# A routed graph layer and an attention layer: a ring of five row tiles for z, an unrolled attention loop, experts split per batch, and the fourth head's score later on TensorE

## The chip, the core and the metric

The kernel runs on one core of a Trainium2 chip. The core has a tensor engine (TensorE: matmuls and transposes into PSUM, which has eight banks of 128 partitions by 512 float32), a vector engine (VectorE, DVE in the profile), a scalar engine (ScalarE, ACT), GpSimd (POOL) and SyncE (SP), which here only issues transfers. Each engine works through its own list of instructions in order; waits on semaphores are the only order between engines. The metric is the device time of one execution, in microseconds. The 0.2% that this measurement can tell from no change are about 5 us.

## What is computed

There are 16 graphs (B) of 512 nodes (N) with 512 features (H). Layer 0 routes each graph to one of four expert matrices, multiplies, aggregates over the adjacency, and normalises over all graphs that took the same expert. Layer 1 is an attention with 16 heads of width 32, whose scores get twice the adjacency as bias. A residual and a layer norm follow each layer.

```python
def layer0(x, adj):
    top1 = argmax(x.mean(axis=1) @ router_w + router_b)          # one expert for each graph
    out = einsum('bnm,bmk->bnk', adj, x @ expert_w[top1])
    mean, var = moments of out over all graphs and nodes of the same expert
    return relu((out - mean[top1]) / sqrt(var[top1] + 1e-5) * gamma[top1] + beta[top1])
def layer1(x, adj):
    a = (q @ k.T) * H ** -0.5 + 2 * adj                          # for each graph and head
    p = softmax(a)                                               # rows of zeros give 0
    return concat(p @ v) @ Wo.T
x1 = layernorm(x + layer0(x, adj))
return layernorm(x1 + layer1(x1, adj))
```

## The kernel before, in words

All large products run as three float32r products of a high and a low part: a tile is copied to its high part (mostly by ACT, line 771), and VectorE subtracts that from the original to get the low part (line 963 and others). Where a row of the profile says "bank<-...", it is such a product or a transpose into a PSUM bank.

**Layer 0** (the first 390 us) goes over the graphs, one turn of a hardware loop for each. For a graph TensorE makes four z tiles (x transposed times adjacency, line 526, 48 matmuls) and four out tiles (z times the selected expert, line 543, 48 matmuls). Between the first and the second z tile it also makes a small product that yields the router's scores (line 551), for which VectorE multiplies the summed x by the four router columns (`score`, line 989) into an SBUF tile. VectorE then picks the expert (`pick`, lines 992 to 1006). Before the loop all four experts are split into high and low parts: ACT copies (`expert_high`, line 815), and POOL (line 433) and VectorE (`expert_low`, line 1010) subtract. Per graph ACT copies the high and the low part of the picked expert (`pick_expert`, line 783) to `w_sel`. At the end of layer 0 the four attention weights are split in the same way (`weight_high` on ACT, `weight_low` on VectorE, lines 844 and 1061), beside the chain of small operations for the normalisation. The results of layer 0 go to DRAM and come back in layer 1.

**Layer 1** takes one batch (graph) after another, in 16 slots of `batch`; a slot is one row tile of 128 queries for one group of four heads. All five engines have such a `batch`, and their order is written out by hand. In slot s TensorE makes the four score products of the slot after (line 621; three first, the fourth by `next_scores((3,))`, line 719, since it reuses the bank of the first), half of a dense product (q, k, v or output, line 606), in even slots the V products of the two slots before (`weigh_v`, line 636), the four probability transposes (line 652), and the other half of the dense product. Every fourth slot it spreads the inverse row sums by a transpose (`spread_recip`, line 644), which POOL has prepared from VectorE's inverse (line 470). VectorE adds the adjacency to each score and takes row maxima (`bias_and_max`, line 1177), ACT takes the exponentials (line 891) and copies most transposes out of PSUM.

The rows `z` (four tiles of 128 by 512) carry two things in turn: the residual and output of batch b-1 and the input x plus layer 0's y of batch b+1. What is done when is set by tables of slots at the top of the file:

```python
O_STEPS  : slot of output product of tile t      {1: 0, 2: 1, 3: 2, 5: 3}
O_NORMED : VectorE normalises, POOL stores it    {3: 0, 4: 1, 5: 2, 7: 3}
X_LOADS  : POOL loads x tile t of batch b+1      {4: 0, 5: 1, 6: 2, 8: 3}   # line 48
Y_STEPS  : y transposed, VectorE adds x and y    {5: 0, 6: 1, 7: 2, 8: 3}   # add_y, line 1149
XT_EARLY, XT_MIDDLE = {8: 0, 9: 1}, {9: 2, 10: 3}    # transposes of the normalised x1
```

`load_x` (line 479) writes the place of output tile t and so waits for its store (`store_out`, line 477). The normalised x1 goes to DRAM after slot 9 in one transfer (`spill_x1`, line 376) and comes back as the residual after slot 13 in one (`load_x1`, line 380). Also on SP: the packing of k and q for the score products (line 373) and the next batch's adjacency, one tile in each of slots 12 to 15 (line 358). Batches 0 and 15 are written out; batches 1 to 14 are seven turns of a loop of two batches:

```python
def iterations(eng, body):                       # line 305
    body(0, 0, True, False)
    with eng.Fori(0, B // 2 - 1) as i:
        body(i * 2 + 1, 1, False, False)
        body(i * 2 + 2, 0, False, False)
    body(B - 1, 1, False, True)
```

## Time and profile before

| what | value |
|---|---|
| three timed runs | 2426.78, 2429.72, 2431.78 us; median 2429.72 |
| the profiled execution | 2437.01 us; span from first to last instruction 2435.4 us |
| TensorE | busy 2191.6 us (90%), mean granted clock 0.948 |
| VectorE, ScalarE, GpSimd | busy 1565.0 (64%), 1614.9 (66%), 317.0 us (13%) |
| transfers | 297.77 MB, mean 122 GB/s |

How to read it: the profiled execution took 0.3% more than the median of the timed ones, so terms are added up against it. Busy shares are means over the whole span; what an engine did in one stretch is read from the views by window. Matmul ends are modelled, and a TensorE that is shown busy may be running at half its clock; the granted clock stands beside it (1.00 is 2.4 GHz, 0.50 is 1.2 GHz). "idle before <- X" names what ended an engine's idle time; "issue" means that the trace shows nothing it waited for.

### The profile page before, as it was taken

The numbers are of one execution on the slowest core, as the hardware profiler recorded it, in microseconds if no ns is written. First come the engines' busy times: TensorE is split into PE (matmuls) and PEld (weight loads), VectorE is DVE, ScalarE is ACT, GpSimd is POOL, SyncE is SP. The second block draws the span as 40 slices with busy tenths as digits, with TensorE's granted clock in tenths as the row PEclk, the third lists the DMA queues.
The fourth block names the chain that finished last, engine by engine and source line by source line (L and its number), as shares of the span: only waits on it lengthen the run. The fifth ranks groups of instructions, "written<-read, shape, count | busy, mean of one in ns | idle before, by whom it ended". The sixth has DMA issues, their size and how long they took to land.

```text
span 2435.4 us, 48543 instructions
## 1 busy us (share of the span) xinstructions
PE 2191.6 (90%) x14627; PEld 1737.5 (71%) x14627; DVE 1565.0 (64%) x3998; ACT 1614.9 (66%) x3529; POOL 317.0 (13%) x662
## 2 busy tenths in 40 slices
PE   5999996799898889888988898889899988989896
PEld 4888885577776677677766676777677766777774
DVE  6667766367666566656665657575757675757575
ACT  4554553578676668676766676677767776767675
POOL 2000001011111111101110202020202020202011
PEclk8999998899999999999999999999999998999999
DMA  6444342868585758575858586667667676666672
GB/s 240 140 155 152 123 139 104 113 95 154 96 148 94 133 95 149 99 133 104 141 103 138 106 134 110 123 106 137 106 123 121 114 131 110 120 108 123 111 107 55
DMA packets 147523, 297.77 MB, mean 122 GB/s; under 512 B 12978, under 2 KB 13010, under 8 KB 147154
## 3 DMA queue, kind: packets, MB, share of 16 engines
q1 hardware_dynamic: 135954, 256.96, 56.5%
q0 software_dynamic: 11328, 37.76, 5.9%
q8 instruction: 131, 2.15, 0.5%
q14 instruction: 110, 0.90, 0.2%
HBM read 110.12 MB, written 50.33 MB: 66 GB/s over the span
## 4 chain that ended last, share of the span: by engine, by line
PE 55%; issue 21%; DMA 14%; DVE 6%; ACT 1%; POOL 1%; SPq 0%; DVEq 0%; POOLq 0%; ACTq 0%
PE bank L606 22%; PE bank L652 15%; PE bank L636 8%; PE bank L621 7%; DMA z<-in_x_dram 6%; DMA out_dram<-z 4%; DMA adj_sb<-in_adj_dram 3%; DVE prob L1177 2%; PE bank L586 1%; DVE st_ln L1136 1%; PE bank L644 1%; DVE z L1149 1%; DMA qp<-stage_q 1%; ACT prob L891 1%; PE bank L578 0%
## 5 line engine op out<-in xcount | busy, mean ns | idle before, releaser
L1177 DVE CUSTOM_DVE_ANT_0 prob<-bank,adj_sb 128x512 f32<-128x512 f32 x1024 | 657.2, 685 | 140.5 <-PE bank L621 120.1
L891 ACT ACTIVATE prob<-prob,neg_max 128x512 f32<-128x512 f32 x1024 | 730.9, 722 | 14.7 <-DVE neg_max L1186 11.3
L771 ACT ACTIVATE probT<-bank 128x512 f32<-128x512 f32 x832 | 461.5, 593 | 361.5 <-PE bank L652 357.8
L652 PE MATMUL bank<-ident,prob 128*128 128x128 f32 x4096 | 565.4, 283 | 5.0 <-ACT probT L771 5.0
L652 PEld LDWEIGHTS bank<-ident,prob 128*128 128x128 f32 x4096 | 489.1, 145 | 107.9 <-issue 55.3
L621 PE MATMUL bank<-kp,qp 128*128 128x512 f32 x1024 | 359.4, 433 | 99.9 <-DVE row_max L1177 48.9
L1191 DVE COPY probT<-bank 128x512 f32<-128x512 f32 x192 | 131.9, 687 | 295.9 <-PE bank L652 249.7
L621 PEld LDWEIGHTS bank<-kp,qp 128*128 128x128 f32 x1024 | 180.8, 195 | 140.5 <-DVE row_max L1177 67.7
L636 PE MATMUL bank<-probT,v 128*32 128x256 f32 x4096 | 249.6, 384 | 0.5 <-issue 0.5
L606 PE MATMUL bank<-xT,wkT 128*128 128x512 f32 x768 | 211.5, 413 | 2.7 <-DVE z L1149 2.7
L606 PE MATMUL bank<-woT,oT 128*128 128x512 f32 x768 | 204.2, 402 | 0.0
L606 PE MATMUL bank<-wvT,xT 128*128 128x512 f32 x768 | 202.9, 407 | 1.2 <-ACT v L771 1.2
L891 ACT ACTIVATION_READ_ACCUMULATOR prob<-prob,neg_max 128x1 f32 x1024 | 203.6, 199 | 0.0
L606 PE MATMUL bank<-xT,wqT 128*128 128x512 f32 x768 | 201.6, 398 | 0.0
L526 PE MATMUL bank<-adjT,x_part 128*128 128x512 f32 x768 | 185.0, 397 | 13.9 <-DVE adjT L976 13.9
L636 PEld LDWEIGHTS bank<-probT,v 128*32 128x32 f32 x4096 | 120.9, 110 | 105.1 <-issue 40.0
L543 PE MATMUL bank<-zT,w_sel 128*128 128x512 f32 x768 | 179.7, 394 | 4.7 <-ACT w_sel L771 4.7
L526 PEld LDWEIGHTS bank<-adjT,x_part 128*128 128x128 f32 x768 | 145.4, 191 | 44.5 <-issue 13.8
L543 PEld LDWEIGHTS bank<-zT,w_sel 128*128 128x128 f32 x768 | 146.0, 190 | 35.8 <-ACT w_sel L771 5.1
L606 PEld LDWEIGHTS bank<-xT,wkT 128*128 128x128 f32 x768 | 146.3, 197 | 32.7 <-DVE z L1149 3.1
L606 PEld LDWEIGHTS bank<-wvT,xT 128*128 128x128 f32 x768 | 144.7, 196 | 29.8 <-ACT v L771 1.4
L606 PEld LDWEIGHTS bank<-woT,oT 128*128 128x128 f32 x768 | 140.9, 190 | 28.4 <-DVE oT L963 0.4
(114 smaller groups left out, 2140.4 us busy)
## 6 DMA issues: line engine op xcount, KB each, us to landing
kp<-stage_k SPq DMA_DIRECT2D x256, 256.0 KB, 6.6
qp<-stage_q SPq DMA_DIRECT2D x256, 256.0 KB, 7.9
x_raw<-in_x_dram SPq DMA_DIRECT2D x16, 1024.0 KB, 7.1
adj_raw<-in_adj_t_dram SPq DMA_DIRECT2D x16, 1024.0 KB, 9.2
outT_spill<-outT SPq DMA_DIRECT2D x16, 1024.0 KB, 5.3
v<-outT_spill SPq DMA_DIRECT2D x16, 1024.0 KB, 11.3
z<-in_x_dram POOLq DMA_DIRECT2D x64, 256.0 KB, 4.0
adj_sb<-in_adj_dram SPq DMA_DIRECT2D x64, 256.0 KB, 7.9
```

Source lines behind the costliest of these rows:

```text
L526: ins = mm(z_bank[i][:, :], x_part[a][:, mt, i * P:(i + 1) * P], adjT[c][:, mt, :], start=(mt == 0 and n == 0), stop=(mt == NT - 1 and n = ...
L543: ins = mm(ps[:, :], w_sel[a][:, ht, i * P:(i + 1) * P], zT[c][:, ht, :], start=(ht == 0 and n == 0), stop=(ht == NT - 1 and n == 2))
L586: ins = nc.tensor.transpose(ps[:, ht * P:(ht + 1) * P], z[:, t, ht * P:(ht + 1) * P], ident[:, :])
L606: ins = mm(ps[:, :], w, m, start=(t == 0 and n == 0), stop=(t == NT - 1 and n == 2))
L621: mm(s_bank[j][:, :], qp[:, g % 2, j, t * P:(t + 1) * P], kp[:, g % 2, j, :], start=True, stop=True).then_inc(s_ps, 1)
L636: ins = mm(pv_bank[j * HD:(j + 1) * HD, (t - 1) * P:(t + 1) * P], v[:, par, mt, c:c + HD], probT[:, j, mt, :], start=(mt == 0), stop=(mt = ...
L644: ins = nc.tensor.transpose(t_bank[0][:, t * P:(t + 1) * P], recip_wide[:, J * t:J * t + J, :].rearrange("p a d -> p (a d)"), ident[:, :])
L652: ins = nc.tensor.transpose(t_bank[j % 2][:, mt * P:(mt + 1) * P], prob[:, s % 2, j, mt * P:(mt + 1) * P], ident[:, :])
L771: return nc.scalar.activation(dst, src, ACT.Copy, scale=scale)
L891: nc.scalar.activation(prob[:, s % 2, j, :], prob[:, s % 2, j, :], ACT.Exp, scale=2.0, bias=neg_max[:, s % 2, j:j + 1], accum_out=row_sum[ ...
L1177: nc.vector.tensor_tensor_reduce(prob[:, s % 2, j, :], s_bank[j][:, :], adj_sb[:, t, :], 1.0, LOWEST, ALU.add, ALU.max, row_max[:, g % 2, ...
L1191: nc.vector.tensor_copy(probT[:, j, :, s % 2 * P:(s % 2 + 1) * P], by_block(t_bank[j % 2])).then_inc(pT_dve, 1)
```

## The change

Four things are changed together.

1. z gets a fifth row tile, and x1 and residual tiles follow each other round the ring of five (`x1_tile`, `residual_tile`). `load_x` of tile t now waits for the store of tile t-1 (tile 0 for the spill and transposes of the x1 before), and its slots are 2, 4, 5 and 6. x1 is spilled and reloaded in four transfers of a tile each.
2. The attention loop is written out: all 16 batches stand one after the other in every engine's program, and counts that were registers become constants.
3. The experts stay in SBUF as they are. Per graph ACT copies the picked one to the high part of `w_sel`, and VectorE subtracts for the low part (`sel_low`); POOL has no part in it. The router's products are written to two PSUM banks. The attention weights come one after the other through one buffer and are split in batches 1 to 4 of layer 0 (five turns of that loop are written out on ACT and VectorE).
4. In each slot of layer 1 the fourth head's score product stands behind the V product and the transposes of heads 0 and 1.

The diff, cut to its core:

```diff
-X_LOADS = {s + 1: i for s, i in O_NORMED.items()}
+X_LOADS = {2: 0, 4: 1, 5: 2, 6: 3}
+def x1_tile(b, t):
+    return (NT * (2 * b - 2) + t) % (NT + 1)
+def residual_tile(b, t):
+    return (NT * (2 * b + 1) + t) % (NT + 1)
...
-            w_exp = [sb(l0, f"w_exp{p}", [P, E, NT, H], F32R) for p in range(2)]
-            raw = [sb(l0, f"w_raw{i}", [P, NT, H]) for i in range(4)]
+            expert = sb(l0, "expert", [P, E, NT, H])
+            w_raw = sb(l0, "w_raw", [P, NT, H])
...
-            z = sb(l1, "z", [P, NT, H])
+            z = sb(l1, "z", [P, NT + 1, H])
...
+        product_bank = bank[6:8]
...
-        def iterations(eng, body):
-            body(0, 0, True, False)
-            with eng.Fori(0, B // 2 - 1) as i:
-                body(i * 2 + 1, 1, False, False)
-                body(i * 2 + 2, 0, False, False)
-            body(B - 1, 1, False, True)
+        def iterations(body):
+            for b in range(B):
+                body(b, b % 2, b == 0, b == B - 1)
...
# SyncE
             def spill_x1(b):
                 wait_apart(sp, x1_done, NT * b + NT)
-                sp.dma_start(rows(x1_dram, b), z[:, :, :]).then_inc(x1_spilled, 16)
+                for t in range(NT):
+                    sp.dma_start(row_tile(x1_dram, b, t), z[:, x1_tile(b, t), :]).then_inc(x1_spilled, 16)
             def load_x1(b, last):
-                if last:
-                    for t in range(NT):
-                        wait_apart(sp, out_stored[t], 16 * b)
-                else:
-                    wait_apart(sp, x1_spilled, 16 * (b + 2))
-                    wait_apart(sp, xT_ps, NT * (b + 2))
-                sp.dma_start(z[:, :, :], rows(x1_dram, b)).then_inc(x1_back, 16)
+                sp.wait_ge(x1_spilled, 64 * (b + 1 if last else b + 2))
+                sp.wait_ge(xT_ps, NT * (b + 1 if last else b + 2))
+                for t in range(NT):
+                    if t == 0 or last:
+                        need(sp, out_stored[NT - 1 if t == 0 else t - 1], 16 * b)
+                    sp.dma_start(z[:, residual_tile(b, t), :], row_tile(x1_dram, b, t)).then_inc(x1_back, 16)
...
# GpSimd
-            for e, tiles in ((0, slice(0, NT)), (1, slice(0, NT)), (3, slice(NT // 2, NT))):
-                pool.wait_ge(experts_hi, e + 1)
-                nc.gpsimd.tensor_tensor(w_exp[1][:, e, tiles, :], raw[e][:, tiles, :], ...
-            pool.wait_ge(experts_lo, E + 1)
+            pool.wait_ge(outT_ps, NT)
             for i, w in enumerate((WkT, WqT, WvT, WoT)):
-                pool.dma_start(raw[i][:, :, :], w.rearrange("(t p) n -> p t n", p=P)).then_inc(raw_in[i], 16)
+                need(pool, w_lo, i)
+                pool.dma_start(w_raw[:, :, :], w.rearrange("(t p) n -> p t n", p=P)).then_inc(raw_in, 16)
...
             def load_x(b, t, first):
-                if first and t == 0:
-                    wait_apart(pool, x1_spilled, 16)
-                    wait_apart(pool, xT_ps, NT)
-                if not first:
-                    wait_apart(pool, out_stored[t], 16 * (b - 1))
-                pool.dma_start(z[:, t, :], row_tile(x, b, t)).then_inc(x1_x_in[t], 16)
+                if t == 0:
+                    pool.wait_ge(x1_spilled, 64 * b)
+                    pool.wait_ge(xT_ps, NT * b)
+                else:
+                    need(pool, out_stored[t - 1], 16 * (b - 1))
+                pool.dma_start(z[:, x1_tile(b, t), :], row_tile(x, b, t)).then_inc(x1_x_in[t], 16)
...
# TensorE, in batch
-                    next_scores((3,))
                     if s > 0 and s % 2 == 0:
                         weigh_v(b, s - 1, par)
...
                     prob_transpose(b, s, 0)
                     t_bank_freed(1, b, s)
                     prob_transpose(b, s, 1)
+                    next_scores((3,))
...
# ScalarE
-                src = f32(w_exp[part][:, bass.ds(pick_expert.no, 1), :, :]).rearrange("p o t n -> p (o t) n")
-                copy(w_sel[part][:, :, :], src).then_inc(sel_lo if part else sel_hi, 1)
+                copy(w_sel[0][:, :, :],
+                     expert[:, bass.ds(no, 1), :, :].rearrange("p o t n -> p (o t) n")).then_inc(sel_hi, 1)
...
             batch0(0)
-            with act.Fori(1, B - 1) as b:
+            for b in range(1, 5):
                 batch0(b)
+                weight_high(b - 1)
+            with act.Fori(5, B - 1) as b:
+                batch0(b)
...
# VectorE
-                    nc.vector.tensor_tensor_reduce(x_rw[:, e % 2, :], x_sum[:, :], rw[:, e, :], ...
+                    nc.vector.tensor_tensor_reduce(product_bank[e % 2][:, :], x_sum[:, :], rw[:, e, :], ...
...
+            def sel_low(b):
+                wait_apart(dve, route, 5 * b + 4)
+                no = dve.value_load(index8[0:1, 0:1], min_val=0, max_val=E - 1)
+                dve.wait_ge(sel_hi, b + 1)
+                tt(w_sel[1][:, :, :], expert[:, bass.ds(no, 1), :, :].rearrange("p o t n -> p (o t) n"),
+                   f32(w_sel[0][:, :, :]), ALU.subtract).then_inc(sel_lo, 1)
...
             sum_x(0)
-            z_low(0, (0,))
             dve.wait_ge(router_in, 16 * 2)
             score(0)
-            z_low(0, (1,))
+            z_low(0, (0,))
             pick(0)
-            expert_low(2, slice(0, NT))
-            z_low(0, (2,))
-            expert_low(3, slice(0, NT // 2))
+            z_low(0, (1, 2))
+            for e in range(E):
+                dve.wait_ge(experts_in[e], 16)
+            sel_low(0)
             z_low(0, (3,))
...
                 keep_stats(b)
-                z_low(b + 1)
+                z_low(b + 1, (0,))
+                sel_low(b + 1)
+                z_low(b + 1, (1, 2, 3))
...
             batch0(0)
+            for b in range(1, 5):
+                batch0(b)
+                weight_low(b - 1)
+            with dve.Fori(5, B - 1) as b:
+                batch0(b)
```

Elsewhere the tiles of z are addressed through `x1_tile` and `residual_tile`, the counts of `x1_spilled` and `x1_back` are four times as large, and `pick` also waits for `sel_hi`.

## Rows read from the trace of the kernel before

**Rows 1.** The page, part 1: busy time of each engine, share of the span, instructions.
```profile
PE 2191.6 (90%) x14627; PEld 1737.5 (71%) x14627; DVE 1565.0 (64%) x3998; ACT 1614.9 (66%) x3529; POOL 317.0 (13%) x662
```

**Rows 2.** Busy time by window, layer 0: length, busy us (instructions), clock, transfers.
```profile
200.00:300.00 100.00, 100.00 (x444) 81.68 (x444) 72.75 (x142) 53.38 (x55) 0.00 (x0) 1.00 0.37 126
```

**Rows 3.** The same by window, layer 1: PE, PEld, DVE, ACT, POOL, clock, DMA share, GB/s.
```profile
506.67:527.87 21.20, 17.76 (x115) 14.26 (x115) 13.25 (x34) 12.42 (x29) 0.79 (x2) 0.92 0.64 122
622.18:646.79 24.61, 18.90 (x115) 15.17 (x115) 13.36 (x34) 11.89 (x27) 1.43 (x3) 0.86 0.56 112
1625.31:1650.14 24.83, 19.47 (x115) 15.56 (x114) 13.36 (x34) 11.89 (x27) 1.42 (x3) 0.79 0.56 111
2252.76:2278.45 25.69, 19.22 (x116) 15.42 (x115) 13.36 (x34) 11.89 (x27) 1.42 (x3) 0.80 0.56 108
...
1610.66:1625.31 14.65, 13.56 (x107) 10.77 (x107) 12.75 (x34) 11.88 (x28) 5.66 (x12) 1.00 0.81 133
1676.76:1690.06 13.30, 13.30 (x101) 10.65 (x101) 7.99 (x26) 10.19 (x27) 1.72 (x4) 1.00 1.06 206
796.11:819.75 23.64, 16.04 (x102) 12.41 (x101) 8.58 (x26) 10.31 (x27) 1.72 (x4) 0.78 0.92 170
1799.90:1821.70 21.80, 16.49 (x111) 12.35 (x110) 9.29 (x29) 10.68 (x27) 1.72 (x4) 0.84 0.96 173
2049.34:2072.77 23.43, 15.74 (x101) 12.29 (x100) 8.57 (x26) 10.12 (x27) 1.71 (x4) 0.78 0.91 168
...
1690.06:1706.70 16.64, 14.76 (x97) 11.37 (x96) 8.82 (x23) 10.69 (x25) 0.00 (x0) 0.90 0.91 170
```

**Rows 4.** The waits: who waited for whom, us in total, times, longest.
```profile
DVE z L1149 <- DMA z<-in_x_dram: 132.5, 21, 9.2
...
PE bank L621 <- DVE row_max L1177: 48.9, 48, 2.2
PE bank L621 <- issue: 41.9, 6, 7.7
...
DVE prob L1177 <- DMA adj_sb<-in_adj_dram: 14.8, 12, 2.8
```

**Rows 5.** Order of time, batch 9, slots 5 to 9 (last row batch 14): start, length.
```profile
1607.37 0.55 POOL L477 DMA_DIRECT2D out_dram<-z  x1 [0.99 <-DVE z L1142]
...
1616.18 0.62 POOL L485 DMA_DIRECT2D z<-in_x_dram  x1 [6.89 <-DMA out_dram<-z]
...
1629.53 0.63 POOL L485 DMA_DIRECT2D z<-in_x_dram  x1 [4.85 <-DMA out_dram<-z]
...
1636.64 0.69 DVE L1149 TENSOR_TENSOR z<-bank,z 128x512 f32<-128x512 f32 x1 [7.54 <-DMA z<-in_x_dram]
...
1637.39 1.12 PE L586 MATMUL bank<-ident,z 128*128 128x128 f32 x4 [4.28 <-DVE z L1149]
...
2232.68 0.69 DVE L1149 TENSOR_TENSOR z<-bank,z 128x512 f32<-128x512 f32 x1 [4.29 <-DMA z<-in_x_dram]
```

**Rows 6.** Order of time, batch 9, slots 4 to 6, around spread, scores and transposes.
```profile
1595.11 1.05 POOL L470 TENSOR_TENSOR recip_wide<-inv_sum,zeros_inv 128x512 f32<-128x512 f32 x1 [3.29 <-DVE zeros_inv L1201]
...
1596.48 0.60 PE L644 MATMUL bank<-ident,recip_wide 128*128 128x128 f32 x4
...
1608.20 0.94 PE L621 MATMUL bank<-kp,qp 128*128 128x512 f32 x3
...
1610.87 0.69 DVE L1177 CUSTOM_DVE_ANT_0 prob<-bank,adj_sb 128x512 f32<-128x512 f32 x1
...
1612.52 1.09 PE L652 MATMUL bank<-ident,prob 128*128 128x128 f32 x8
```

**Rows 7.** The start of layer 0 in order of time, then two groups by line.
```profile
27.33 0.19 PE L551 MATMUL bank<-score_part,inv_n 128*1 128x4 f32 x2 [8.76 <-DVE score_part L989]
...
42.36 11.89 PE L543 MATMUL bank<-zT,w_sel 128*128 128x512 f32 x39 [4.71 <-ACT w_sel L771]
...
L771 ACT ACTIVATE w_sel<-w_exp 128x2048 fp32r x32 | 61.1, 1911 | 39.6 <-DVE onehot_row L1005 37.3 <-issue 2.3
...
L1069 DVE TENSOR_TENSOR wkT<-w_raw,wkT 128x2048 fp32r<-128x2048 f32 x1 | 2.3, 2294 | 0.1
```

More of the change, by code:

```diff
@@ L153, in gnn_program @@
         with ExitStack() as l1:
-            wT = {m: [sb(l1, f"w{m}T{p}", [P, NT, H], F32R) for p in range(2)] for m in "kqvo"}
             kp = sb(l1, "kp", [P, 2, J, N], F32R)
@@ L186, in gnn_program @@
         experts_in = [sem(f"experts_in{e}") for e in range(E)]
-        experts_hi = sem("experts_hi")
-        experts_lo = sem("experts_lo")
-        raw_in = [sem(f"raw_in{i}") for i in range(4)]
+        raw_in = sem("raw_in")
         adj_in = sem("adj_in")
@@ L411, in batch @@
                         load_x1(b, last)
-            iterations(sp, batch)
+            iterations(batch)
             for t in range(NT):
@@ L798, in z_and_expert @@
                 z_high(b, 0)
-                pick_expert(b, 0)
-                z_high(b, 1)
-                pick_expert(b, 1)
-                z_high(b, 2)
-                z_high(b, 3)
+                pick_expert(b)
+                for t in range(1, NT):
+                    z_high(b, t)
             def copy_outT(b, tiles=range(NT)):
@@ L950, in batch @@
                             relu_yT(b + 1, t, 1 - par)
-            iterations(act, batch)
+            iterations(batch)
             copy_recip(B - 1, G - 1)
@@ L985, in score @@
                 need(dve, score_ps, b)
+                need(dve, route, 5 * b)
                 wait_apart(dve, x_added, 3 * b + 3)
@@ L1089, in _ @@
             link(nc.vector.reciprocal(inv_cnt[:, :], inv_cnt[:, :]))
-            weight_low(0)
-            out_stats(B - 1, 0)
-            weight_low(1)
-            for i in range(1, NT):
+            for i in range(NT):
                 out_stats(B - 1, i)
@@ L1135, in norm_stats @@
                 dve.wait_ge(sum_sem, NT * b + t + 1)
-                nc.vector.bn_stats(st_ln[:, which, t % 2, :], z[:, t, :]).then_inc(st_sem, 1)
+                tile = (residual_tile if which else x1_tile)(b, t)
+                nc.vector.bn_stats(st_ln[:, which, t % 2, :], z[:, tile, :]).then_inc(st_sem, 1)
                 wait_apart(dve, st_sem, NT * b + t + 1)
@@ L1141, in normalise @@
                 dve.wait_ge(rstd_sem, NT * b + t + 1)
-                nc.vector.tensor_scalar(z[:, t, :], z[:, t, :], mv_ln[:, which, t % 2, 0:1],
+                tile = (residual_tile if which else x1_tile)(b, t)
+                nc.vector.tensor_scalar(z[:, tile, :], z[:, tile, :], mv_ln[:, which, t % 2, 0:1],
                                         rstd[:, which, t % 2, 0:1], ALU.subtract, ALU.mult).then_inc(done_sem, 1)
```

86 lines of the change are left out of this document (31 added, 55 removed).

## The prediction

> **What bounds the kernel now.** I read the page first, then busy time by stretch, then the waits, then the order of time around the two largest waits. The page [rows 1] shows TensorE busy for 90% of the span. So the question is where the other tenth lies, and what TensorE does at a low clock. In layer 0 a stretch of 100 us holds 100 us of TensorE and 73 of VectorE [rows 2]: TensorE bounds it, and only its first 43 us have gaps. In the attention I cut the time at each V product (line 636, one for two slots). Two slots without a disturbance take 13.30 us, all of it TensorE at full clock ([rows 3], the stretch from 1676.76). Three kinds of stretch are longer, and together they are the prize.
>
> First, slots 8 and 9 take about 25 us in place of 13 to 16, fourteen times (batches 1 to 14), and 21.20 us in batch 0. Second, six times the step from slot 14 to slot 0 takes 21.8 to 23.6 us (first and last shown). Third, slots 0 and 1 of some batches are longer, up to 16.64 us.
>
> The waits [rows 4] give each a name: VectorE's sum of y waits for x rows (132.5 us), TensorE waits six times for nothing the trace shows (41.9 us), VectorE waits for rows of adj (14.8 us), and TensorE's fourth score waits for VectorE's first maximum (48.9 us).
>
> The order of time [rows 5] shows how the first comes about. x tile 3 can be requested only at 1629.53, after the output store that used the same z rows; the sum that needs it runs at 1636.64 after 7.54 us of waiting; behind it, in VectorE's order, stands all score work, and TensorE stops for 4.28 us and then works at a low clock.
>
> **The sum, part by part.** The profiled execution took 2437.0 us (span 2435.4), 0.3% above the median of the three runs, 2429.7. I sum against the former and then take off these 7.3 us.
>
> *Five z tiles.* With the ring, x tile t of the next batch takes the place of residual tile t-1, and tile 0 that of an x1 tile already spilled. POOL's waits for stores at slots 4, 5 and 6 stay where they are (the store at 1607.37, the load behind it at 1616.18), but each load now brings the next tile, so none of what stands behind them on POOL moves. Tile 0 goes to slot 2, where its waits were met a batch earlier and its issue of 0.6 us stands before one reciprocal root that VectorE uses a slot later. The wait at slot 8 goes. Tile 3 is then requested at about 1616.2 and, with the 7.1 us between request and use at 1629.53, lands near 1623.3, some 6 us before VectorE is free for it (1636.64 less 7.54 is 1629.10). So the wait goes whole. What is it worth? TensorE's own stop is 4.28 us; the next wait, for VectorE's maximum, follows from it and is about 1.0 (48.9 us in 48 such waits). The stretch of 24.83 us had a granted clock of 0.79, so 5.2 us of full clock are missing; I estimate that 3.3 of them fall on work and the rest on the stop. Together 8.6, so that 16.2 to 16.4 us remain; that is more than 13.3 because these slots hold four extra transposes and the displaced dense products. Bounds: 5.4 (no clock back) to 11.5 (down to 13.3). With stretches of 24.61 (first) to 25.69 (last) I take 8.6 x 14 = 120, and 21.2 - 16.4 = 4.8 for batch 0. In batch 14 tile 0 is late as well (4.29 us of waiting, the last of [rows 5]), which costs some 5 us with the clock and goes too. Sum: -130, ends -80 and -165.
>
> Spilling and reloading x1 by tile makes four issues out of one on SP, twice a batch. Behind them on SP stand the packing of k and q and the loads of adj; the packing waits for its own staged tiles and the reload is used a batch's third later, so I cost it at nothing; if that cover fails it shows as the wait for adj, below.
>
> *Straight program.* The six long steps at the loop's end average 22.9 us (three of them in [rows 3]: 23.64, 21.80, 23.43); without the jump 13.30. That is 9.6 x 6 = 58 us, of which 41.9 are the stop itself and the rest low clock. The price of straight code is already in the trace: each turn of the loop is two batches long and runs straight through, and TensorE shows no such stop inside one. The Trainium skill (Runtime: NRT & Kernel Launch, Instruction fetch mechanics) says that a taken branch out of the fetched window stalls while sequential fetch stays hidden. By that rule the 58 us come back whole and no new stop appears, which is the sum's own value. Layer 0's short loop jumps as well, without a gap in the 100 us of [rows 2] (that section's condition on the window allows for it). Counts that become constants spare some instructions of the sequencers; while TensorE has no gap they are worth nothing.
>
> Against this, the stops at the loop's end gave the adj loads time. VectorE waited 14.8 us for adj over the nine other batch changes, 1.6 each; six more of them cost +10. Ends 0 and +20 (all six like the worst stretch, 16.64 against 13.3).
>
> *Layer 0.* The start loses TensorE's waits for the router score (8.76 us) and for the selected expert (4.71) [rows 7], since the four splits of experts are no longer ahead of them; copy (1.91, half of what ACT did before) and subtract (2.29) of the one chosen expert come after the first product's last tile, so I keep some: -10, ends 0 and -13.5. Per batch ACT drops a copy and VectorE gains one subtract of 2.29; VectorE has 27 us free in 100, the subtract stands between z tiles 0 and 1, and behind it wait three subtracts which the second product needs only one after the other. I cost it at nothing; if it doesn't fit, 2.29 x 16 = 37 is the end. Four weight splits (the same 2.29 on VectorE, about as much on ACT) move from the end into batches 1 to 4. At the end they stood beside the normalisation chain and saved nothing by going. In the batches they delay the copy that frees TensorE's output bank: +7 in all, ends 0 and +17. The router's 64 products write PSUM in place of SBUF, and no row shows VectorE writing there. The nearest is the score's bias of the same shape, which reads PSUM and takes 0.69 [rows 6]; a quarter more on each, if all of it showed, would be 11, a quarter less gains nothing as TensorE bounds the stage. I take nothing. Layer 0: -3.
>
> *Fourth score later.* At present the score is issued before the V product and the first transposes. For even slots VectorE begins the fourth bias 2.67 us after the three scores start (1608.20 to 1610.87). Moved, the score comes behind V product and transposes (1612.52 plus 1.09, less the 0.3 that they gain), so the bias begins near 1613.8: VectorE, in order, stands still for 2.9 us, and the exponentials on ACT that need all four maxima start later too, after a pair of copies that start earlier. In quiet slots it has that time. In slots 6 and 7 it works 12.75 of 14.65 us, and 12.75 + 2.9 = 15.65: +1.0 a batch. In slot 3 the same order delays the inverse sums by 0.9 us, and the spread on TensorE that needs them has only 0.3 to spare (POOL ends at 1596.16, spread at 1596.48): +0.6. Another +0.2 in slots 8 and 9. Against it, after an adj wait TensorE can do transposes first: -0.5. Together +1.3 x 15 = +20. Ends: -16 (the waits of 1.02 us of [rows 4], one a batch, gone, and nothing added) and +40.
>
> Sum: -130 - 58 + 10 - 3 + 20 = -161, or 2276 on the profiled execution and **2268** at the median.
>
> **Rivals.**
> (a) *The moved score pays.* If VectorE's stillness is covered everywhere, the term is -16 in place of +20: 2232; half-way 2250. For: TensorE waited 48 times for that maximum. Against: the arithmetic above for slots 6 and 7. Chance 0.22.
> (b) *Transfers become the bound.* The batch gets about 11 us shorter with the same bytes, and from slot 14 on the DMA engines are already full (share 1.06 in [rows 3]). Then each of 15 changes costs what the worst did (3.3); that is 50, of which 15 are paid now, so +35 in place of +10: 2293, and with packs late as well some 2308. For: in the worst stretch TensorE fell to a clock of 0.90 after one such wait. Against: the waits for adj are 1.2 us each on the mean (14.8 in 12). Chance 0.16.
> (c) *The load is still late.* The ring gives its place, but the store it waits for now is one that VectorE finishes later; if tile 3 lands 6 us later than reckoned the stop comes back in part, half of 130: 2333. Chance 0.06.
> (d) *Slower.* Straight code four times as long arrives late while the transfers fill the queues. Place: TensorE's and VectorE's next block of instructions. For: the wait of 7 us after each jump is such an arrival. Price: at 7 us plus low clock, 9.6 each time, as now at the jump. It decides from 17 late blocks on beyond the six (161/9.6), one a batch, and with two a batch the time is about 2268 + 32 x 9.6 = 2575. Against: nothing like it inside a turn. By the section of the Trainium skill named above it does not happen at all. Chance 0.03.
> (e) *Nothing done.* One part has no effect on the order (say the stop is not the jump's): -58 and +10 gone, 2316. Chance 0.03.
>
> The forecast itself, 2255 to 2285, has 0.50.
>
> **Numbers.** Forecast 2268. Leaving out (c), (d), (e) and the outer part of (a) and (b), the range is 2230 to 2308. What this measurement can tell from no change is 0.2%, about 5 us (the three runs differ by as much). Only (d) and a sliver of failures ends above that: faster 0.96, same 0.01, slower 0.03.
>
> **What would show it.** Right: no stop of 5 to 8 us without a cause at all; the sum of y no longer waits for x; slots 8 and 9 near 16.5 us at a clock near 1; 13.3 us at each batch change's first half; first product of the selected expert near 32 us in place of 42; slots 6 and 7 slightly longer, with TensorE waiting for VectorE's copies or for the spread. Wrong: slots 8 and 9 above 20 us; TensorE at low clock in every batch; longer waits for adj than 3 us in most batches; layer 0 batches longer than now in the steady part.

## The result and the profile after

The changed kernel takes 2312.6 us (median of four runs, 2309.4 to 2313.6) beside 2430.8 us before (2426.8 to 2432.3): ratio 0.951, interval 0.950 to 0.953. That is 118 us faster, where 161 were forecast (2268, range 2230 to 2308): the direction is right, the gain is 43 us short, and the time lies just above the range. The profiled execution took 2313.6 us, its span is 2311.7 (2435.4 before). Of e1 below, one run of four took 2417.8 us at a granted clock of 0.84 and is left out of its median of 2257.7 us, while the expectations, written earlier, quote 2259.7 with it.

First the page of the changed kernel, part 1, then its waits (us in total, times, longest). They answer to [rows 1] and [rows 4].

```profile
PE 2147.5 (93%) x14627; PEld 1691.8 (73%) x14627; DVE 1588.3 (69%) x4012; ACT 1574.9 (68%) x3509; POOL 306.6 (13%) x659
```

```profile
DVE prob L1166 <- PE bank L620: 385.8, 246, 4.8
...
DVE prob L1166 <- DMA adj_sb<-in_adj_dram: 41.5, 17, 3.9
ACT v L844 <- DMA v<-outT_spill: 40.4, 14, 6.0
...
PE bank L577 <- DVE z L1206: 22.4, 14, 1.6
...
PE bank L620 <- DVE row_max L1166: 14.6, 7, 2.9
```

Two of these stood so in the kernel before:

```profile
DVE prob L1177 <- PE bank L621: 120.1, 91, 3.3
...
ACT v L863 <- DMA v<-outT_spill: 11.3, 8, 1.8
```

Two waits of [rows 4] are gone: VectorE's for x rows (132.5 us) and TensorE's six stops without a cause (41.9 us; three of at most 0.4 us are left). TensorE's wait for the first maximum went from 48.9 to 14.6 us. What grew: VectorE waits 385.8 us for score products (120.1 before), 41.5 us for adj (14.8), and ACT 40.4 us for v (11.3), the 1 MB of layer 0's result for the next batch, which ACT scales and puts through the relu before TensorE transposes it into y. A new row has TensorE waiting 14 times, once a batch, for VectorE's residual sum.

Next, busy time by window for batch 8 of the changed kernel, cut at the V products as in [rows 3] (columns as there): the stretches from slot 2, 4, 6, 8 and 10.

```profile
1386.45:1400.31 13.86, 13.47 (x101) 10.59 (x101) 11.43 (x34) 11.96 (x29) 3.15 (x8) 1.00 0.70 117
1400.31:1414.41 14.10, 13.53 (x101) 10.56 (x100) 10.13 (x29) 11.41 (x27) 4.89 (x10) 1.00 0.58 115
1414.41:1430.46 16.05, 13.81 (x107) 10.72 (x107) 12.03 (x32) 11.43 (x29) 5.61 (x12) 1.00 0.72 119
1430.46:1447.56 17.10, 15.99 (x114) 12.81 (x115) 13.99 (x36) 11.94 (x29) 1.03 (x3) 1.00 0.79 150
1447.56:1461.33 13.77, 13.77 (x106) 11.09 (x105) 8.04 (x24) 10.36 (x26) 1.77 (x4) 1.00 0.01 1
```

Slots 8 and 9 take 17.10 us at full clock, where [rows 3] had 24.83 at 0.79. But slots 6 and 7 take 16.05 in place of 14.65, and TensorE is idle there for 2.2 us of them.

The same cut through all batches gives the table on which the rest of the text leans. Each entry is the mean, over batches 1 to 14, of the time between the starts of two V products in the order of time, in us. The kernels e1 to e12 are described below.

| kernel | 14 to 0 | 0 to 2 | 2 to 4 | 4 to 6 | 6 to 8 | 8 to 10 | 10 to 12 | 12 to 14 | sum |
|---|---|---|---|---|---|---|---|---|---|
| before | 17.33 | 13.93 | 13.40 | 13.73 | 14.89 | 25.14 | 13.74 | 12.88 | 125.0 |
| changed | 13.49 | 14.44 | 14.87 | 14.10 | 16.04 | 17.11 | 13.77 | 12.93 | 116.8 |
| e1 changed, score put back | 13.30 | 14.77 | 14.41 | 13.34 | 14.56 | 16.25 | 13.74 | 12.88 | 113.3 |
| e2 before, score late | 17.12 | 13.47 | 14.09 | 14.38 | 16.41 | 22.92 | 13.76 | 13.07 | 125.2 |
| e3 before, straight | 13.30 | 14.18 | 14.14 | 13.34 | 14.56 | 25.01 | 13.74 | 12.88 | 121.2 |
| e4 changed, loads late | 13.49 | 13.90 | 14.17 | 14.10 | 16.05 | 20.53 | 13.77 | 12.95 | 119.0 |
| e8 e1, score late outside 2 to 7 | 13.46 | 15.92 | 13.89 | 13.35 | 13.62 | 17.12 | 13.76 | 12.95 | 114.1 |
| e9 changed, VectorE reordered | 13.51 | 13.98 | 14.49 | 13.37 | 14.51 | 16.51 | 13.77 | 12.95 | 113.1 |
| e5 e1, adj first | 13.38 | 12.88 | 15.47 | 13.34 | 14.56 | 16.27 | 13.74 | 12.88 | 112.5 |
| e6 e1, relu later | 13.30 | 14.86 | 13.40 | 13.35 | 14.56 | 16.27 | 13.74 | 12.88 | 112.4 |
| e7 e1, adj first and relu later | 13.39 | 12.88 | 13.30 | 13.38 | 14.56 | 16.26 | 13.74 | 12.88 | 110.4 |
| e10 changed, both reliefs | 13.69 | 12.93 | 13.85 | 14.10 | 16.04 | 17.11 | 13.77 | 12.94 | 114.4 |
| e12 e7, score late in slot 8 | 13.39 | 12.88 | 13.30 | 13.37 | 13.63 | 16.54 | 13.73 | 12.88 | 109.7 |

The start of layer 0, in the order of time of the changed kernel, answers to [rows 7]:

```profile
30.91 11.22 PE L542 MATMUL bank<-zT,w_sel 128*128 128x512 f32 x48 [2.74 <-DVE w_sel L995]
```

The first product with the selected expert starts at 30.91, not 42.36.

### The profile page after: what moved, and what is told of

The parts are those of the page before. It is cut to its first block, busy times and chain, and to the rows that moved or that the text cites. A ratio compares the mean times of both kernels' runs of the same rounds, so it can differ in the third digit from the quotient of the medians.

```text
span 2311.7 us, 42446 instructions
## 1 busy us (share of the span) xinstructions
PE 2147.5 (93%) x14627; PEld 1691.8 (73%) x14627; DVE 1588.3 (69%) x4012; ACT 1574.9 (68%) x3509; POOL 306.6 (13%) x659
## 4 chain that ended last, share of the span: by engine, by line
PE 57%; issue 17%; DVE 10%; DMA 9%; ACT 5%; SPq 1%; POOL 1%; ACTq 0%; DVEq 0%; POOLq 0%
PE bank L605 21%; PE bank L651 15%; PE bank L635 9%; PE bank L620 7%; DMA v<-outT_spill 5%; DMA adj_sb<-in_adj_dram 3%; DVE prob L1166 3%; ACT prob L872 2%; PE bank L525 2%; PE bank L542 1%; DVE z L1130 1%; DVE st_ln L1123 1%; DVE z L1206 1%; PE bank L577 1%; DVE recip L1196 1%
## 5 line engine op out<-in xcount | busy, mean ns | idle before, releaser
L1166 DVE CUSTOM_DVE_ANT_0 prob<-bank,adj_sb 128x512 f32<-128x512 f32 x1024 | 663.8, 687 | 429.4 <-PE bank L620 385.8
L770 ACT ACTIVATE probT<-bank 128x512 f32<-128x512 f32 x832 | 456.7, 589 | 252.9 <-PE bank L651 252.7
L651 PE MATMUL bank<-ident,prob 128*128 128x128 f32 x4096 | 550.9, 278 | 32.8 <-ACT probT L770 32.5
L651 PEld LDWEIGHTS bank<-ident,prob 128*128 128x128 f32 x4096 | 467.5, 142 | 148.4 <-ACT probT L770 55.5
L620 PE MATMUL bank<-kp,qp 128*128 128x512 f32 x1024 | 365.1, 438 | 24.7 <-DVE row_max L1166 14.6
L605 PE MATMUL bank<-wvT,xT 128*128 128x512 f32 x768 | 196.6, 399 | 6.7 <-DVE xT L944 5.6
L605 PE MATMUL bank<-xT,wkT 128*128 128x512 f32 x768 | 199.5, 396 | 0.0
L872 ACT ACTIVATION_READ_ACCUMULATOR prob<-prob,neg_max 128x1 f32 x1024 | 197.8, 193 | 0.0
L525 PE MATMUL bank<-adjT,x_part 128*128 128x512 f32 x768 | 184.1, 396 | 13.3 <-DVE adjT L957 13.3
L525 PEld LDWEIGHTS bank<-adjT,x_part 128*128 128x128 f32 x768 | 144.5, 190 | 43.5 <-issue 13.3
```

The source lines that it names most:

```text
L525: ins = mm(z_bank[i][:, :], x_part[a][:, mt, i * P:(i + 1) * P], adjT[c][:, mt, :], start=(mt == 0 and n == 0), stop=(mt == NT - 1 and n = ...
L605: ins = mm(ps[:, :], w, m, start=(t == 0 and n == 0), stop=(t == NT - 1 and n == 2))
L620: mm(s_bank[j][:, :], qp[:, g % 2, j, t * P:(t + 1) * P], kp[:, g % 2, j, :], start=True, stop=True).then_inc(s_ps, 1)
L651: ins = nc.tensor.transpose(t_bank[j % 2][:, mt * P:(mt + 1) * P], prob[:, s % 2, j, mt * P:(mt + 1) * P], ident[:, :])
L770: return nc.scalar.activation(dst, src, ACT.Copy, scale=scale)
L872: nc.scalar.activation(prob[:, s % 2, j, :], prob[:, s % 2, j, :], ACT.Exp, scale=2.0, bias=neg_max[:, s % 2, j:j + 1], accum_out=row_sum[ ...
```

## The experiments

Every kernel here computes the whole result. Times are medians, ratios are to the kernel before (2430.8 to 2431.3 in these series).

### e1 to e4: the parts one by one

**e1, the score put back.** In the changed kernel, TensorE's `batch`:

```diff
+                    next_scores((3,))
                     if s > 0 and s % 2 == 0:
                         weigh_v(b, s - 1, par)
...
                     prob_transpose(b, s, 1)
-                    next_scores((3,))
```

> The changed kernel (2312.6 us) with one part undone: the fourth head's score is issued ahead of the V product and the first transposes again. Theory (the moved score is the term of the sum that was too small: the V-product intervals of slots 2 to 10 grew by 0.6 + 0.7 + 1.4 + 0.7 = 3.4 us a batch, 51 us over 15 batches): 2260 to 2275, since a shorter batch gives some 5 us back to the waits for adj; VectorE's bias then waits for the score about 120 us in all in place of 386. Rival A (the score costs what the prediction said, +20, and transfers make the rest): 2293. Rival B (the moved score pays and the transfers are the whole miss): 2313 or more.

2257.7 us, ratio 0.929 (0.926 to 0.931): 54.9 us faster than the changed kernel, 2 us more than the theory's range. Both rivals fall. The table shows where: 0.46 in slots 2 and 3 (0.55 where no transfer is late: e10 against e7), 0.76, 1.48 and 0.86 in the next three stretches, and 0.2 at the batch change. Its waits:

```profile
DVE prob L1166 <- PE bank L620: 120.1, 103, 3.3
...
ACT v L844 <- DMA v<-outT_spill: 64.4, 14, 7.1
...
PE bank L620 <- DVE row_max L1166: 43.9, 42, 2.6
...
DVE prob L1166 <- DMA adj_sb<-in_adj_dram: 31.6, 17, 3.2
```

The wait for the first maximum, which the moved score was to spare, is back with 43.9 us, and the kernel is faster all the same.

**e2, the late score alone**, the same lines moved the other way in the kernel before.

> The kernel before (2430.8 us) with the moved score alone. Theory: the slots 2 to 7 grow by about 2.7 us a batch as in the changed kernel, and slots 8 and 9, which wait for x, start later by as much without making it good: +30 to +45, 2460 to 2475. Rival A (+1.3 a batch): 2450. Rival B (the 48 waits for the first maximum go, nothing is added): 2415.

2444.0 us, ratio 1.006 (1.004 to 1.008): 13 us slower. The sign is right, the size is not; it is below both the theory and rival A. The table shows why: the stretches from slot 2 to 8 grow by 2.9 us, but slots 8 and 9 give 2.2 back. There VectorE stood waiting for x in any case. Its wait and slots 8 and 9 of batch 9 (columns as in [rows 3], which has this stretch at 24.83 us, 19.47 busy, clock 0.79):

```profile
DVE z L1149 <- DMA z<-in_x_dram: 90.3, 15, 7.9
...
1633.08:1655.86 22.78, 17.68 (x114) 13.94 (x115) 14.17 (x36) 12.52 (x29) 1.84 (x4) 0.93 0.64 124
```

VectorE's wait for x falls from 132.5 to 90.3 us. On the mean of the 14 batches TensorE's idle time in slots 8 and 9 falls from 6.20 to 4.97 us, and its busy time from 18.95 to 17.95, at a granted clock of 0.90 in place of 0.83. So a good half of the 2.2 us is delay that the wait hid, and the rest is clock. The late score was cheap in the kernel before and became dear when the ring took that wait away.

**e3, straight code alone**, the loop of the kernel before written out:

```diff
-        def iterations(eng, body):
-            body(0, 0, True, False)
-            with eng.Fori(0, B // 2 - 1) as i:
-                body(i * 2 + 1, 1, False, False)
-                body(i * 2 + 2, 0, False, False)
-            body(B - 1, 1, False, True)
+        def iterations(body):
+            for b in range(B):
+                body(b, b % 2, b == 0, b == B - 1)
```

> The kernel before with the attention's 16 batches written out one after the other and nothing else: no loop, no jump. Theory (the stop of 7 us at each loop turn is the jump's, and costs 9.6 with the low clock): 58 less, of which up to 10 go to adj waits at the six changes: 2373 to 2383, and no wait of TensorE without a cause above 2 us. Rival (the stop comes from something else at the batch change, such as transfers): 2425 to 2431. Rival (four times as much straight code arrives late): above 2431.

2377.6 us, ratio 0.978 (0.976 to 0.980): 54 less, as the theory had it, and both rivals fall. No TensorE wait without a cause is left in its list of waits, and the step from slot 14 to slot 0 takes 13.3 us in every batch. Sixteen batches of straight code arrive in time. This agrees with the sentence of the Trainium skill (Runtime: NRT & Kernel Launch, Instruction fetch mechanics) that sequential fetch stays hidden. But another wait grows, from 11.3 us in the kernel before:

```profile
ACT v L859 <- DMA v<-outT_spill: 51.8, 14, 5.5
```

Slots 0 to 4 take 28.32 us in place of 27.33, so the stops at the loop's end had given this transfer time as well.

**e4, five tiles, but late loads**, in the changed kernel:

```diff
-X_LOADS = {2: 0, 4: 1, 5: 2, 6: 3}
+X_LOADS = {s + 1: i for s, i in O_NORMED.items()}
```

> The changed kernel with the five tiles kept, but the four x loads requested at slots 4, 5, 6 and 8 as before. Theory (what the ring buys is that tile 3 can be requested a slot and a half earlier): the stop at slots 8 and 9 is back, 7.9 us a batch and some more: 2425 to 2445. Rival (the place of the request matters little, the store it waited for was the cause): 2313 to 2330.

2348.5 us, ratio 0.966 (0.964 to 0.969): 36 slower than the changed kernel, between the theory and the rival. Slots 8 and 9 go to 20.5, not to 25. The order of time in batch 9 tells why (the V product of slot 8 begins at 1568.90):

```profile
1569.12 0.62 POOL L484 DMA_DIRECT2D z<-in_x_dram  x1
...
1579.95 0.69 DVE L1138 TENSOR_TENSOR z<-bank,z 128x512 f32<-128x512 f32 x1 [5.26 <-DMA z<-in_x_dram]
```

The load goes out 0.2 us after the V product of slot 8. In the kernel before it went out 4.2 us after it (1629.53 against 1625.31, [rows 3, 5]), because it waited for the store of its own rows. So the prize of slots 8 and 9 has two parts. With the score late in all three kernels the stretch takes 22.92 us (e2: four tiles), 20.53 (e4: five tiles, late loads) and 17.11 (changed): 2.4 us come from no longer waiting for that store and 3.4 from the earlier slot. How the two share the prize with the score early was not run.

### e5 to e7: the transfers

With the score put back, the stretches from slot 0 to slot 4 took 29.2 us, where two undisturbed ones take 26.2. The order of time of e1 shows one of the late adj tiles (first row: SP issues the packing of k, second row: the adj tile behind it, third: its use):

```profile
1455.49 3.51 SPq L376 DMA_DIRECT2D kp<-stage_k  x4
1459.05 0.59 SPq L361 DMA_DIRECT2D adj_sb<-in_adj_dram  x1
...
1470.98 0.69 DVE L1166 CUSTOM_DVE_ANT_0 prob<-bank,adj_sb 128x512 f32<-128x512 f32 x1 [2.33 <-DMA adj_sb<-in_adj_dram]
```

SP's earlier issue ended at 1449.2 (1447.38 and 1.79, the reload of x1); from there it stood until 1455.49 for the packing's staged tile, with the adj load behind it.

**e5, adj first**, on SP, over e1:

```diff
+                    if s >= 12 and not last:
+                        load_adj(b + 1, s - 12, True)
                     if kind in "kq" and is_live(s, first, last):
                         pack(kind, b + rel, i)
                     if s == 9 and not last:
                         spill_x1(b + 1)
-                    if s >= 12 and not last:
-                        load_adj(b + 1, s - 12, True)
```

> The kernel with the score put back (2259.7 us), and on SP the load of an adj tile issued ahead of the packing of the same slot instead of behind it. Theory (adj comes late because its issue stands on SP behind a pack that waits for its staged tile, 10 us for the third tile): VectorE's waits for adj fall from 31.6 us to under 8, the two stretches from slot 0 to slot 4 from 29.2 to about 27.5 us: 2230 to 2240. Rival (the engines are full at that time, an earlier issue lands no earlier): 2255 to 2262. Rival (the wait goes, and ACT's wait for v, 64.4 us now, takes its place): 2250 to 2258.

2252.7 us, ratio 0.927 (0.925 to 0.930): only 5 us better, about what the measurement can tell from nothing. The wait for adj is gone from the list, slots 0 and 1 take 12.88 in every batch, but slots 2 and 3 went from 14.4 to 15.5. There ACT's wait for v, as long as in e1 (64.4), now holds the batch up:

```profile
ACT v L844 <- DMA v<-outT_spill: 62.6, 14, 7.6
```

That was the last rival.

**e6, the relu later**, over e1: `RELU_STEPS = {2: (0, 1), 3: (2, 3)}` in place of `{1: (0,), 2: (1, 2), 3: (3,)}`.

> The kernel with the score put back (2259.7 us), and ACT's first relu of the next batch's v one slot later (slots 2 and 3 for the four tiles in place of 1 to 3). Theory (ACT waits for a 1 MB load that cannot be issued before the batch has begun and lands 15.5 us later): ACT's 64.4 us of waiting for v fall below 10, the stretch from slot 2 to slot 4 goes from 14.4 to about 13.4: 2240 to 2248. Rival (ACT has the time, the waits for adj hold the batch up): 2255 to 2262.

2249.1 us, ratio 0.925 (0.924 to 0.927): 9 better, 1 us short of the theory's range. The wait for v is gone, that for adj remains, and slots 0 and 1 stay at 14.9:

```profile
DVE prob L1166 <- DMA adj_sb<-in_adj_dram: 31.3, 17, 3.0
```

**e7, both.**

> Both of the above. Theory (the two waits are all that is left of the transfers' part of the miss, 3.0 us a batch): 2216 to 2226, slots 0 to 4 at 26.2 us in every batch. Rival (the transfers themselves are the bound and only change the place where they show): 2235 to 2255.

2220.4 us, ratio 0.913 (0.912 to 0.915): 37 better than e1, where the two alone brought 5 and 9; the theory holds. Each of the two waits covered the other: TensorE needs VectorE's scores and ACT's copies in the same slots. At this length the transfers are no bound. The same bytes go through in a batch shortened to 110.4 us, and no group of waits for adj is left. The SP queue of e7 around the reload of x1 (the adj tile no longer stands behind the packing):

```profile
1424.81 1.81 SPq L390 DMA_DIRECT2D z<-x_spill  x4
1426.66 0.43 SPq L361 DMA_DIRECT2D adj_sb<-in_adj_dram  x1
1433.42 3.51 SPq L376 DMA_DIRECT2D kp<-stage_k  x4
```

### e8 to e10: why the late score costs

**e8, late in slots 8 to 15, 0 and 1 only**, over e1: `next_scores((3,))` stands ahead of the V product if s is in 2 to 7, else behind the two transposes.

> The kernel with the fourth score late in slots 8 to 15, 0 and 1 alone, early in slots 2 to 7. Theory (the late score costs where VectorE has no room, slots 2 to 7, and is worth nothing in quiet ones; the one regular wait for the maximum, 1.0 us at slot 8, goes, but the copies behind it stand still instead): the stretches from slot 2 to slot 8 as with the score put back (13.3, 13.3, 14.6), slots 8 and 9 within 0.9 of 16.25: 2250 to 2272. Rival (it pays where VectorE has room): slots 8 and 9 near 15.3 and the changes of batch shorter, 2235 to 2246.

2273.4 us, ratio 0.935 (0.934 to 0.937): 16 slower than e1, just above the theory's range, and the rival falls. Slots 4 and 5 are as in e1. At slot 8 the late score wins 0.94 us ahead of the V product (14.56 to 13.62) and loses 0.87 behind it. From slot 14 to slot 4 it costs 0.8 us a batch, and 3.8 us once at the end (from slot 14 of batch 14 to slot 14 of the last batch 101.24 against 97.46; the last batch has fewer dense products, which may be why). On balance it pays neither at slot 8 nor at the batch change.

**e9, VectorE reordered.** The order of time of the changed kernel in slot 6 shows the price being paid (VectorE first, then TensorE):

```profile
1417.65 0.69 DVE L1166 CUSTOM_DVE_ANT_0 prob<-bank,adj_sb 128x512 f32<-128x512 f32 x1 [2.90 <-PE bank L620]
...
1418.46 0.69 DVE L1206 TENSOR_TENSOR z<-bank,z 128x512 f32<-128x512 f32 x1
...
1416.28 1.09 PE L651 MATMUL bank<-ident,prob 128*128 128x128 f32 x8
1417.13 0.48 PE L620 MATMUL bank<-kp,qp 128*128 128x512 f32 x1
1419.20 0.65 PE L577 MATMUL bank<-ident,v 128*128 128x128 f32 x4 [1.60 <-DVE z L1206]
```

VectorE stands 2.90 us for the fourth score. Behind that score's bias, in its order, stands the residual sum, which empties a dense bank; TensorE wants that bank next (for y) and stands 1.60 us. The experiment changes VectorE's order alone:

```diff
-                    if ahead:
-                        bias_and_max(nb, ns, (3,))
-                        negate_max(nb, ns)
                     if s in XT_EARLY and not last:
                         xT_low(b + 1, XT_EARLY[s], xT_bank[XT_EARLY[s]])
                     if kind == "o" and there:
                         add_residual(b - 1, i, dense_bank[(s - 1) % 2])
+                    if ahead:
+                        bias_and_max(nb, ns, (3,))
+                        negate_max(nb, ns)
+                    if kind == "o" and there:
                         out_stats1(b - 1, i)
```

> The changed kernel (2312.6 us, score late in every slot), with VectorE's order altered: the low half of the transposes (slots 8, 9) and the sum of the output projection with its residual (slots 2, 3, 4, 6) come ahead of the fourth head's bias and maximum, in place of behind them. Theory (the late score costs because VectorE, in order, stands still for it with ready work behind, and TensorE then waits for that work, as for the residual sum for 1.6 us at slot 6): the stretches from slot 2 to slot 8 lose 1 to 2.5 us of the 3, and slots 8 and 9 some of theirs: 2275 to 2300. Rival (the cost is ACT's, whose exponentials need all four maxima): 2313 or more.

2263.6 us, ratio 0.931 (0.929 to 0.933): 49 of the 55 us are back, more than the theory asked; the rival falls for all but the last 6. The order of time in e9, same slot, VectorE and then TensorE:

```profile
1386.56 0.69 DVE L1206 TENSOR_TENSOR z<-bank,z 128x512 f32<-128x512 f32 x1
1389.53 0.69 DVE L1166 CUSTOM_DVE_ANT_0 prob<-bank,adj_sb 128x512 f32<-128x512 f32 x1 [2.28 <-PE bank L620]
...
1389.01 0.48 PE L620 MATMUL bank<-kp,qp 128*128 128x512 f32 x1
1389.33 0.60 PE L577 MATMUL bank<-ident,v 128*128 128x128 f32 x4
```

VectorE still stands 2.28 us for the score, but TensorE goes straight on. Over the whole span VectorE stands nearly as long as before (385.8):

```profile
DVE prob L1166 <- PE bank L620: 321.0, 223, 4.4
```

So the standing still costs little by itself (e9 is 6 us above e1); what costs is the work queued behind it which TensorE needs. The same order with the score early was not run, but there it had nothing to free: in e1 no wait of TensorE for the residual sum or for the low half of the transposes is listed.

**e10, both reliefs with the late score**, i.e. the edits of e5 and e6 in the changed kernel.

> The changed kernel, score late in every slot, with the loads of adj ahead of the packs and the relu a slot later. Theory (the score's cost and the transfers' are separate): the two reliefs bring what they brought with the score put back, 39 us, and the late score costs 53 again: 2270 to 2278. Rival (the late score costs only because transfers hold VectorE up as well, or covers for a part of them): below 2255, or above 2290.

2283.0 us, ratio 0.939 (0.937 to 0.942): between the theory and its rival. The four corners:

| us | transfers as changed | relieved | relief |
|---|---|---|---|
| score late | 2312.6 | 2283.0 | 29.6 |
| score early | 2257.7 | 2220.4 | 37.3 |
| late costs | 54.9 | 62.6 | |

The two costs are nearly separate. They overlap by 7.7 us, some 0.5 a batch. That TensorE can do transposes first after a late adj tile would explain it; no row here shows it.

### e11 and e12

**e11, the layer-0 part alone** in the kernel before (experts split per batch, weights split inside batches 1 to 4, router products in PSUM).

> The kernel before (2430.8 us) with the experts split per batch and the weights split inside batches 1 to 4, its attention program untouched. Theory (the start gains 11.45 us, the five batches lose some 5, the end gains 2, as the trace of the changed kernel has it): 2420 to 2425. Rival (the prediction's -3): 2428.

2429.5 us, ratio 1.000 (0.998 to 1.002): no difference that can be measured. The first V product comes 6.2 us earlier (460.4 against 466.6 in the kernel before), and in the attention VectorE's waits for adj are 21.6 us in place of 14.8, with slots 0 and 1 at 14.6 in place of 13.9. But a batch as a whole takes 125.0 us in both traces, so they do not show where the 6 us went. The theory's 6 to 11 us for the total are not shown.

**e12, late in slot 8 alone**, over e7, and there only behind the V product.

> The fastest so far (2220.4 us: score early, adj first, relu later), with the fourth score late in slot 8 alone and only behind the V product, not behind the transposes. There TensorE waits 1.0 us a batch for the first maximum. If the V product covers that wait and VectorE's delay of about 0.9 us is absorbed in the same slot: 2206 to 2212. If slots 8 and 9 give it back as with the score late there before (0.94 won, 0.87 lost): 2217 to 2222.

2209.9 us, ratio 0.909 (0.907 to 0.911): the fastest of all, 10.5 better than e7 and 103 better than the changed kernel. The stretch from slot 6 to 8 falls from 14.56 to 13.63, and slots 8 and 9 take 16.54 (16.26): the V product covers the wait, and VectorE is late by less. Busy time by window, 900 us of e12:

```profile
1200.00:2100.00 900.00, 894.64 (x6702) 713.22 (x6695) 652.01 (x1768) 716.69 (x1705) 148.59 (x324) 1.00 0.78 137
```

TensorE works for 894.64 of 900 us at full clock. With this work for TensorE there is little left to win in these batches by order alone.

## Why the prediction came out as it did

The account can be made step by step, with e1 as the bridge: from the kernel before to e1 the span fell from 2435.4 to 2259.9, by 175.5; from e1 to the changed kernel it rose by 51.8 (54.9 by the medians).

- **The ring** (-130, ends -80 and -165): right. Slots 8 and 9 go from 25.14 to 16.25 in e1, the very 16.2 to 16.4 forecast: 8.89 x 14 = 124; batch 0 gives 5.0 (21.20 to 16.25) and batch 14, slots 4 and 5, 4.5 (17.88 to 13.34). Together -134. The wait goes whole, and the clock with it (0.83 to 1.00 on the mean). Batch 9 of e1, slots 8 and 9:

```profile
1520.42:1536.68 16.26, 16.14 (x115) 12.64 (x115) 13.15 (x34) 11.51 (x28) 0.78 (x2) 1.00 0.76 155
```

  The split was a little off: of the 8.89 us, 6.07 are TensorE's idle time (6.20 to 0.13; 5.3 estimated) and 2.82 its busy time at the low clock (18.95 to 16.13; 3.3 estimated). Both parts that e4 separates, the store no longer waited for and the earlier slot, were in the forecast's account.
- **The straight program** (-58): right. 17.33 to 13.30 over 14 batches is -56, and e3 alone measured 54, with its adj waits in it. The six steps average 22.7 us, not 22.9: the stretch given as 21.80 us ends with a V product that had begun at 1820.64, so it took 20.74.
- **Adj waits that lose their relief** (+10, ends 0 and +20): too small. Slots 0 to 4 go from 27.33 to 29.18 in e1: 1.85 x 14 = +26 (27.33 to 29.31, +28, in the changed kernel, of which about 7 are the late score's in slots 2 and 3). This term was mis-sized: it lies beyond its own end of +20. That end was set with 16.64 against 13.3 for the worst stretch from slot 0; the trace has one of 17.04 (batch 8), and 12.88 undisturbed, which would have made it 25. The step looked only at adj. A good part of it is ACT's wait for v, which stood in the trace of before with 11.3 us and which I did not price (51.8 with straight code alone, 64.4 in e1), and the two cover each other, so that neither alone tells the cost. Straight code alone accounts for 14 of the 26 (27.33 to 28.32 in e3). And the cause is not full engines, as rival (b) had it: e7 takes all of it away (26.18) by earlier issue of the one and later use of the other.
- **Layer 0** (-3): in the trace of the changed kernel the first product of the selected expert is 11.45 us earlier (forecast 10), batches 1 to 5 lose up to 1.1 us each at the second out tile, 5.2 in all (forecast +7 for the weights), and the attention's first V product starts 5.0 us earlier in e1, 8.8 in the changed kernel. By itself the part changes nothing measurable (e11). Writing the router's products to PSUM shows no cost, as taken.
- **Smaller stretches**, not in the sum: slots 4 to 8 lose 5.5 us over the batches (13.41 to 13.34, 14.89 to 14.56).
- These make -134 - 56 + 26 - 5 - 6 = -175, which is e1. The forecast without its score term was -181. That the two are so near is in part luck: the 16 us that the third term lacked are offset by 4 in the ring, 2 in layer 0 and 6 that were not in the sum.
- **The fourth score later** (+20, ends -16 and +40): this is the step that failed. It measured +52 by the spans and +55 by the medians, beyond its own upper end. The mechanism was the right one (VectorE, in order, stands still for some 2.9 us; 2.90 was measured in slot 6), and so were the first two places: slots 6 and 7 were to cost 1.0 and cost 1.48, slots 2 and 3 cost 0.55 of the 0.6 expected. In slots 2 and 3 I had asked what stands behind the fourth bias in VectorE's order (the inverse sums) and when TensorE wants it, and the price was right. Everywhere else I asked only whether VectorE has room in the stretch (12.75 + 2.9 against 14.65). So I had +0.2 in slots 8 and 9 where 0.86 was measured, nothing in slots 4 and 5 where 0.76 was and nothing for the end, which lost 3.9 us (97.46 to 101.40, measured as in e8). In slot 5 TensorE waits for VectorE's low half of q, here in batch 8 of the changed kernel:

```profile
1409.51 0.65 PE L577 MATMUL bank<-ident,v 128*128 128x128 f32 x4 [0.57 <-DVE stage_q L944]
```

  The credit of 0.5 a batch after adj waits agrees with the four corners (7.7 us in all). The term's lower end was misread: it took one wait for the first maximum a batch, 16 us, where [rows 4] has 48 in 16 batches, 48.9 us; 29 us of them went with the late score (43.9 in e1 to 14.6).

Of the rivals, (a), that the moved score pays, falls by e1 and, where VectorE has room, by e8; (b) has the right place but not the right cause; (c), (d) and (e) fall by the waits that are gone and by e3. The signs named at the end of the prediction came nearly as written (17.1 us in slots 8 and 9 for 16.5, 30.91 for 32), but for one: in slots 6 and 7 TensorE waits for the residual sum, not for copies or the spread.

## What to carry over

When a wait is moved on one engine, don't ask only whether the engine behind it has idle time: list what is queued behind its waiting instruction and who needs that next, for this is what the wait costs, and what a change of order can give back (e9: 49 of 55 us). A delay placed in front of a wait can hide in it, so a part that costs 13 us in the old kernel (e2) can cost 55 beside another part that removes the wait. Two late transfers which feed different engines in the same slots hide each other; relieve both before judging either (5 and 9 us alone, 37 together).

## What was not expected of the hardware

**Two elementwise engines in each other's way.** In the kernel before, at the start, two adds of 128x512 on VectorE took 9.88 us while POOL subtracted 128x2048 twice in 9.49 us (order of time). The same adds for later graphs, with POOL idle, take 0.69 us each:

```profile
14.18 9.49 POOL L433 TENSOR_TENSOR w_exp<-w_raw,w_exp 128x2048 fp32r<-128x2048 f32 x2 [12.07 <-ACT w_exp L771]
...
14.35 9.88 DVE L971 TENSOR_TENSOR x_sum<-x_sum,x_raw 128x512 f32<-128x512 f32 x2
```

In the changed kernel POOL does nothing at that time, and the same two adds take 1.42 us. The router's products that follow write PSUM in 0.70 to 0.73 us each, where they wrote SBUF in 0.68 to 0.69:

```profile
13.78 1.42 DVE L952 TENSOR_TENSOR x_sum<-x_sum,x_raw 128x512 f32<-128x512 f32 x2
16.82 0.70 DVE L971 CUSTOM_DVE_ANT_0 bank<-x_sum,rw 128x512 f32<-128x512 f32 x1 [1.62 <-DMA rb<-in_L_gnn_router_b_dram]
...
17.44 0.73 DVE L971 CUSTOM_DVE_ANT_0 bank<-x_sum,rw 128x512 f32<-128x512 f32 x1
```

**Transfers had more room than their shares suggested.** At the batch change the busy share of the DMA engines is above 1 (1.06 in [rows 3]), and rival (b) took that for engines that are full. With adj issued earlier and nothing changed in the bytes, the waits for it go; late issue had made them. The transfer itself got no shorter. The third adj tile goes out 9.65 us after the V product of slot 14 in e1 (1459.05, 1449.40) and 0.67 us before it in e7 (1426.66, 1427.33). From issue to landing it takes (e1, then e7):

```profile
DMA to landing us min/median/max: 11.9/11.9/11.9
...
DMA to landing us min/median/max: 13.5/13.5/13.5
```
